# Loads of x by whole steps: two buffers of 16 KB a partition in place of four of 8 KB

**Trace summary.** One profiled execution on the slowest core, in us unless ns is written; L12 is line 12 of the kernel. 1 busy time (PEld: TensorE's weight loads), 2 busy tenths in 40 slices (PEclk: granted clock), 3 DMA queues, 4 the chain that ended last, 5 costly groups with the idle time before them and its releaser, 6 DMA issues.

```text
span 2881.3 us, 61925 instructions
## 1 busy us (share of the span) xinstructions
PE 2622.9 (91%) x21504; PEld 2394.8 (83%) x21504; DVE 1458.0 (51%) x2443; ACT 807.7 (28%) x1921; POOL 533.3 (19%) x609
## 2 busy tenths in 40 slices
PE   8998999989999899988999999998899989999863
PEld 7997999869998799977989788997899879998642
DVE  2226444564446544465444744448344574446762
ACT  1225222342223322243222422225222242223410
POOL 0001121121212211121111211112112221121330
PEclk9999999999999999999999999999999999999986
DMA  6550799869998699986999769997799868996899
GB/s 215 162 162 29 262 330 323 276 229 308 316 325 278 208 331 321 324 273 228 327 326 315 250 228 320 323 323 249 255 314 324 303 235 285 323 323 230 316 385 386
DMA packets 284163, 809.77 MB, mean 281 GB/s; under 512 B 20992, under 2 KB 21632, under 8 KB 283904
## 3 DMA queue, kind: packets, MB, share of 16 engines
q1 hardware_dynamic: 148736, 537.66, 51.4%
q10 hardware_dynamic: 135168, 268.45, 30.1%
HBM read 537.59 MB, written 268.44 MB: 280 GB/s over the span
## 4 chain that ended last, share of the span: by engine, by line
PE 42%; DMA 24%; issue 22%; DVE 5%; POOL 2%; ACT 1%; SPq 1%; POOLq 0%; DVEq 0%; ACTq 0%
PE psum L395 26%; DMA out<-x 17%; PE psum L380 8%; DMA x<-x 6%; DVE x L713 3%; PE psum L416 2%; POOL pr L321 1%; PE psum L450 1%; PE psum L505 1%; DMA out<-QK 1%; POOL s_hl L297 1%; PE psum L486 1%; PE psum L443 1%; SPq L212 1%; PE psum L406 1%
## 5 line engine op out<-in xcount | busy, mean ns | idle before, releaser
L395 PE MATMUL psum<-wqkv,x 128*128 128x192 f32 x8192 | 1433.6, 331 | 38.0 <-issue 24.3
L395 PEld LDWEIGHTS psum<-wqkv,x 128*128 128x128 f32 x8192 | 1361.4, 192 | 69.8 <-issue 39.1
L713 DVE SCALAR_TENSOR_TENSOR x<-psum,bias_o,x 128x1024 f32<-128x1024 f32 x480 | 615.6, 1284 | 308.5 <-DMA x<-x 168.0
L741 DVE TENSOR_TENSOR QK<-psum,bias_qkv 128x256 f32 (+1 forms) x512 | 217.1, 424 | 792.5 <-PE psum L395 792.2
L380 PE MATMUL psum<-s_hl,wo_hi 128*128 128x512 f32 (+1 forms) x1024 | 472.1, 461 | 131.1 <-DVE x L713 103.0
L598 ACT ACTIVATE pt<-psum 128x128 f32<-128x128 f32 x512 | 141.8, 277 | 1236.9 <-DVE QK L741 1235.5
L380 PE MATMUL psum<-s_hl,wo_lo 128*128 128x512 f32 (+1 forms) x1024 | 417.1, 407 | 0.0
L380 PEld LDWEIGHTS psum<-s_hl,wo_hi 128*128 128x128 f32 x1024 | 200.9, 196 | 198.7 <-DVE x L713 125.2
L276 POOL TENSOR_TENSOR pr<-pr,rs 128x256 f32<-128x256 f32 x128 | 78.5, 613 | 1364.4 <-DVE rs L725 1364.4
L297 POOL TENSOR_TENSOR s_hl<-S_late,s_hl (+1 forms) x182 | 231.6, 1273 | 288.7 <-ACT s_hl L576 244.6
L380 PEld LDWEIGHTS psum<-s_hl,wo_lo 128*128 128x128 f32 x1024 | 201.9, 197 | 24.2
(11 more groups left out here) (40 smaller groups left out, 1741.9 us busy)
## 6 DMA issues: line engine op xcount, KB each, us to landing
x<-x ACTq DMA_DIRECT2D x256, 1024.0 KB, 7.7
x<-x SPq DMA_DIRECT2D x480, 512.0 KB, 6.3
out<-x SPq DMA_DIRECT2D x480, 512.0 KB, 7.0
QK<-x SPq DMA_DIRECT2D x32, 512.0 KB, 9.2
out<-QK SPq DMA_DIRECT2D x32, 512.0 KB, 9.4
wqkv<-wqkv_t SPq DMA_DIRECT2D x1, 384.0 KB, 6.1
V<-wo_t SPq DMA_DIRECT2D x2, 128.0 KB, 8.7
bias_qkv<-qkv_b SPq DMA_DIRECT2D x1, 64.0 KB, 6.9
```

The lines of the kernel that those rows point to most:

```text
L395: last = nc.tensor.matmul(bank[p % 2][:, r * 3 * D:(r + 1) * 3 * D], x1[slot][:, k, at:at + W], wqkv[:, k, :], start=(k == 0), stop=(k == ...
L713: nc.vector.scalar_tensor_tensor(out=x_in, in0=ps.rearrange("p a n -> p (a n)"), scalar=bias_o[:, o:o + 1], in1=x_in, op0=ALU.add, op1=ALU ...
L741: nc.vector.tensor_tensor(QK[:, :, bass.ds(s * ROWS + 2 * p, 2), :], bank[p % 2][:, 0:6 * D].rearrange("p (r q d) -> p q r d", r=2, q=3)[: ...
```

**Starting point.**

| | us |
|---|---|
| median of 3 runs (2882.7 to 2886.7) | 2885.77 |
| the profiled execution | 2883.44 |
| its span | 2881.3 |
| TensorE busy in it (matmul) | 2622.9 (91%) |
| VectorE busy | 1458.0 (51%) |
| ScalarE busy | 807.7 (28%) |
| GpSimd busy | 533.3 (19%) |

**Task.**

```python
qkv = jnp.einsum('bchw,oc->bohw', x, qkv_w) + qkv_b[None, :, None, None]
q, k, v = jnp.split(qkv, 3, axis=1)
attn_h = jax.nn.softmax(jnp.einsum('bqhw,bkhw->bwqk', q, k), axis=-1)
out_h = jnp.einsum('bwqk,bkhw->bqhw', attn_h, v)
attn_v = jax.nn.softmax(jnp.einsum('bqhw,bkhw->bhqk', q, k), axis=-1)
out_v = jnp.einsum('bhqk,bkhw->bqhw', attn_v, v)
out = gamma * (out_h + out_v)
out = jnp.einsum('bchw,oc->bohw', out, out_w) + out_b[None, :, None, None]
return out + x
```

**Change tried.** x1 becomes two buffers of a whole step (8 rows, runs of 4 KB, 2 MB a load), one for even and one for odd steps. The load for step s + 2 is issued after p = 3 of step s, the last part that reads the buffer. A step waits once for its x, at p = 0. The end's further x2 buffers are cut from the new ones.

```diff
@@ -17,8 +17,6 @@
 ROWS = 8
 STEPS = H // ROWS
 PAIRS = ROWS // 2
-CHUNK = 4
-SLOTS = ROWS // CHUNK
 AHEAD = 2
 ROUND = 4
 BESIDE = 3
@@ -79,12 +77,11 @@
         S = sb("S", [P, H // 2, W])
         S_late = sb("S_late", [P, LATE * PAIRS, W])
 
-        x1 = [sb(f"x1_{i}", [P, KT, CHUNK * W]) for i in range(AHEAD * SLOTS)]
+        x1 = [sb(f"x1_{i}", [P, KT, ROWS * W]) for i in range(AHEAD)]
         x2 = [sb(f"x2_{o}", [P, ROWS * W]) for o in range(OC)]
 
         x_end = [[x2[o][:] for o in range(OC)],
-                 *[[x1[n * SLOTS + o // 2][:].rearrange("p k n -> p (k n)")[:, o % 2 * ROWS * W:(o % 2 + 1) * ROWS * W]
-                    for o in range(OC)] for n in range(AHEAD)]]
+                 *[[x1[n][:, o, :] for o in range(OC)] for n in range(AHEAD)]]
         x_end += [[QK[:].rearrange("p q r d -> p (q r d)")[:, (n * OC + o) * ROWS * W:(n * OC + o + 1) * ROWS * W]
                    for o in range(OC)] for n in range(SETS - 1 - AHEAD)]
 
@@ -114,7 +111,7 @@
         ident_ready = sem("ident_ready")
         consts_ready = sem("consts_ready")
 
-        x1_loaded = [sem(f"x1_loaded{i}") for i in range(AHEAD * SLOTS)]
+        x1_loaded = [sem(f"x1_loaded{i}") for i in range(AHEAD)]
         x2_loaded = [sem(f"x2_loaded{o}") for o in range(OC)]
         stored = [sem(f"stored{o}") for o in range(OC)]
         end_loaded = [x2_loaded] + [[sem(f"end_loaded{n}_{o}") for o in range(OC)] for n in range(1, SETS)]
@@ -385,12 +382,12 @@
             def qkv(b, s, p):
 
                 t = b * STEPS + s
-                slot = s % AHEAD * SLOTS + 2 * p // CHUNK
-                if 2 * p % CHUNK == 0:
+                slot = s % AHEAD
+                if p == 0:
                     pe.wait_ge(x1_loaded[slot], (b * (STEPS // AHEAD) + s // AHEAD + 1) * 16)
                 pe.wait_ge(v_kept, t * PAIRS + max(p - 1, 0) + 1)
                 for r in range(2):
-                    at = (2 * p % CHUNK + r) * W
+                    at = (2 * p + r) * W
                     for k in range(KT):
                         last = nc.tensor.matmul(bank[p % 2][:, r * 3 * D:(r + 1) * 3 * D],
                                                 x1[slot][:, k, at:at + W], wqkv[:, k, :],
@@ -556,10 +553,9 @@
 
         @block.scalar
         def _(act):
-            def load_x1(b, s, even, h):
-
-                slot = even * SLOTS + h
-                act.dma_start(x1[slot][:], xk[b, :, :, bass.ds(s * (ROWS * W) + h * CHUNK * W, CHUNK * W)])\
+            def load_x1(b, s, slot):
+
+                act.dma_start(x1[slot][:], xk[b, :, :, bass.ds(s * (ROWS * W), ROWS * W)])\
                    .then_inc(x1_loaded[slot], 16)
 
             def high_parts(b, s, held, at, row_halves=(0, 1)):
@@ -600,9 +596,9 @@
                                          ACT.Copy).then_inc(v_kept, 1)
                     if lag and p == 2:
                         diagonal(b, s - 1)
-                    if following and 2 * (p + 1) % CHUNK == 0:
-
-                        load_x1(*following, 2 * p // CHUNK)
+                    if following and p == PAIRS - 1:
+
+                        load_x1(*following)
                     if split is not None and p == 1:
                         high_parts(b - 1, split, *source(split))
                 act.wait_ge(vt_done, t + 2)
@@ -683,8 +679,7 @@
                 middle(b, second)
 
             for s in range(AHEAD):
-                for h in range(SLOTS):
-                    load_x1(0, s, s, h)
+                load_x1(0, s, s)
             opened(act, v_kept, v_stored, v_exp, bd_ready, s_hi, ch_kept_act, h_exp, *pt_ready)
             act.wait_ge(weights_loaded, 16 * N_WEIGHTS)
             act.wait_ge(consts_ready, 3)
```

**Effect.** Run time went up by 2.8%.

The kernel after takes 2968.8 us (median of 4 runs, 2957.54 to 2975.26) against 2886.23 us (4 runs, 2882.7 to 2889.43). The ratio is 1.0282, 95% interval 1.0247 to 1.0317: slower by 2.8%.

A forecast was written before the change was run, and what follows sets the result against it. In the projecting steps of images 1 to 7 TensorE and the DMA engines were taken as both almost full, with a stall of about 2.4 us a round. The sum was 2886 - 34 + 4 = 2856 us, between 2812 and 2905.

The forecast's parts named there:

- the loop of SyncE's stores and reloads: Images 1 to 7, projecting steps: stores of 8 us each and a 6 us reload stand behind TensorE's stall, about 2.4 us a round.
- longer runs were priced at SyncE's 2.75 us a MB: ScalarE queue's x1 loads: at 2.75 in place of 3.23 us a MB, a round's 8.4 MB cost 4.0 us less DMA time.
- half of the stall of 2.4 us a round was to be given back: TensorE's stall over 28 rounds: at most 67 us come back; half was taken, 34 us.
- the likeliest sum: Whole kernel: 2886 - 34 + 4 = 2856 us, with a chance of 0.58 for faster.
- the prediction's argument for a slower kernel: Burst lands late or takes engines from SyncE's stores: TensorE loses 1 us more in each of 112 steps; about 2930 us; slower 0.29.
- The first step was to wait 4 us longer for its 2 MB: Kernel start: the first step waits for 2 MB, not 1, so its wait of 12.4 us grows by an estimated 4 us.
- 2 MB need 13 to 15 us and have 14 to 18: Loads issued at a step's end: 2 MB land in some 13 to 15 us, needed 14 to 18 us later; slack shrinks.

**Why the prediction was wrong.**

The cause of the 2.8%: x1, of which q, k and v are made, now comes as one load of 2 MB a step. Of the four loads of a round, the one that is issued at the end of the second of its three projecting steps stands about 1 us ahead of SyncE's reload of the other x (x2, to which the projection is added), on which VectorE, and then TensorE, wait next. In the 6 us behind its issue the ScalarE queue held 85% of the DMA engines, in place of 31%, and the reload took 10.3 us in place of 5.4 (medians of the 28 rounds). Two runs show it. With that one load of each round issued some 4 us later, all else as after the change, the reload took 4.3 us and the kernel 2865.48 us in place of 2968.8. With it left in place but every load cut into four of 0.5 MB, issued together, it took 2873.5 us, the reload 6.7. The loss has two parts: TensorE's waits for VectorE's additions grew from 103.0 to 154.1 us, and TensorE was busy 2659.0 us in place of 2622.9, since the granted clock fell to 0.50 for 3.4 us or more after 23 of the 24 stalls of 3 us and more, and stood there for 251.5 us of the span in place of 161.1.

Point by point:

- That the limit is the loop of SyncE's stores and reloads, which ends in a stall of TensorE in the last projecting step of a round, was right. All 24 stalls of 3 us or more after the change stand there.
- **The step that failed first: longer runs were priced at SyncE's 2.75 us a MB and were to save 4 us of DMA time a round.** They saved next to nothing: 3.18 us a MB after the change against 3.23 before, and 3.18 again with the runs lengthened alone, in which form the kernel took 2888.26 us (1.0015, interval 0.9994 to 1.0036). The two queues differed in price for other reasons than the run size. With four loads of 0.5 MB in the same runs the ScalarE queue took 26.6% of 2872.1 us, 2.85 us a MB: such a price also holds how two queues mix.
- **The step that failed worst: half of the stall of 2.4 us a round was to be given back.** In the likeliest sum the burst of 2 MB only halved the gain, without a price of its own; a loss from it stood only in the prediction's argument for a slower kernel, at 2930 us. That argument, by which the burst takes the engines from the loop, was the one that came true, but its size and place were off. It isn't 1 us in each of 112 steps, and it isn't SyncE's stores (the two ahead of the reload took 13.7 us together in the round shown, 16.0 before): it is the reload behind one load a round, with a stall that grew from some 2.4 to 4 or 5 us (waits 51.1 us longer in all), and the slower matmuls behind it are a term of 36.1 us that the prediction didn't have.
- The first step was to wait 4 us longer for its 2 MB. It didn't: 11.9 us at the start against 12.4.
- That 2 MB need 13 to 15 us and have 14 to 18 was near enough (median 12.8 us, longest 17.2): behind the start TensorE waited 1.2 us in all for x1. The danger was not that the load came late but what it kept waiting.

My first theory behind the result, that the bunching of 2 MB at the end of a step was all of it, was also too simple. Two loads of 1 MB bunched in the same place took 2914.92 us with runs of 2 KB and 2918.02 us with 4 KB, a third of the loss; four of 0.5 MB cost nothing. So the cut of the 2 MB counts, and it counts together with the place.

What stays open is how a larger load holds the engines longer. Cutting it also lets SyncE's reload be issued while the later parts still wait for theirs, so the runs don't part a head start in the queue from longer turns. A head start seems to count by itself: in the two rounds after the change in which the reload was issued only 0.15 and 0.29 us behind the same load of 2 MB, it landed after 8.0 and 8.5 us, the ScalarE queue held 57 and 56% of the engines, and no stall reached 3 us. The Trainium skill, "DMA: Bandwidth & Descriptors", section "Queues, rings and completion order", says that a DMA engine takes turns between queues and drains a whole packet of descriptors of one before it goes to the other. The ScalarE queue's shares of the 6 us behind the issue of the reload, medians of 28 rounds, were 85% with one load, 70% with two in runs of 4 KB (76% in runs of 2 KB) and 52% with four. They would agree with turns that grow with the load, and as well with less of the load standing ahead of the reload; no run here shows the size of a turn.

**What to carry to other kernels.**

When two queues share the DMA engines, cut or delay the load that nobody waits for yet, so that it doesn't stand just ahead of the one on which the critical loop waits: here 4 us of delay in one load of four was worth 103 us, and a cut into four 95 us. Don't read the price of a run length from another queue's row (2.75 us a MB there, 3.18 measured here), and don't trust a median time to landing that fell (6.3 to 4.8 us) while the waits for the same loads rose (168.0 to 230.2 us). A stall of TensorE that grows from some 2.5 us to 4 or 5 us may cost more than its length: here slow matmuls followed nearly all of the long ones and few of the short ones.

**What the hardware showed that was not expected.**

- Runs of 4 KB in place of 2 KB made no measurable difference to the DMA time of 268 MB (3.18 and 3.23 us a MB) nor to the kernel's.
- The same 2 MB, issued in one, two or four loads back to back, gave 2968.8, 2918.02 and 2873.5 us. The Trainium skill, "DMA: Bandwidth & Descriptors", section "Rules for kernel authors", advises at least 1 MiB a load for the highest bandwidth. Here loads of 0.5 MB gave the faster kernel, and their DMA time was no longer (2.85 us a MB against 3.18), because what mattered was another queue's landing time; the measurement decides.
- The granted clock fell to 0.50 after 23 of 24 stalls of 3 us or more with the change, and after 6 of the 22 stalls of 2 us or more in the kernel before; of two stalls of 2.58 us there, one was followed by it and one was not. With two bunched loads of 1 MB in runs of 2 KB TensorE waited hardly longer in sum (109.9 us against 103.0) but was busy 28 us longer (2650.9 against 2622.9).
